# A gated attention and expert kernel: attention matrices in the output banks, 22 weight pieces split in later stages, one half-precision value for a token's number

## The chip, the cores and the metric

The kernel runs on one core of a Trainium2 chip. The metric is the device time of one execution in microseconds (us), the median over the runs. The engines of the core are TensorE (PE in the rows; its weight load is PEld), VectorE (DVE), ScalarE (ACT), GpSimd (POOL) and SyncE (SP), which issues most of the transfers. They run on their own and wait for one another through semaphores.

## The reference

Four residual steps over x, 32 x 64 rows of 512 (2,048 rows, 16 tiles of 128), cut to what matters here:

```python
x = x + tanh(g_xattn[0]) * L0_xattn(layernorm(x), ctx, ctx, ...)   # linear attention, 8 heads
x = x + tanh(g_ffn[0])   * L0_ffn(layernorm(x), ...)               # 4 streams, 50 Sinkhorn rounds
x = x + tanh(g_xattn[1]) * L1_xattn(layernorm(x), ctx, ctx)
x = x + tanh(g_ffn[1])   * L1_ffn(layernorm(x), ...)               # 16 experts, top 4, and a shared one

# L0_xattn, per batch of 64 channels x 512 positions
qh = softmax(Wq q, over the head's 64 channels) * SCALE
kh = softmax(Wk k, over the positions)
out = einsum('bhde,bhdn->bhen', einsum('bhdn,bhen->bhde', kh, Wv v), qh)
out = Wo out + bo;  out / norm(out) * g * sqrt(64)

# L1_ffn
topk_w, topk_idx = top_k(sigmoid(x @ gate_w.T) + bias, 4)
z = silu(x @ Wg[e].T) * (x @ Wu[e].T);  out = sum over e of cw[e] * z @ Wd[e].T   (+ the shared expert)
```

## The kernel before

The program is a row of stages, each a block of one instruction stream per engine; a block ends when all its engines have. The order inside is written by hand.

**The first stage** computes the attention of `L0_xattn` for the 16 tiles. Each tile t has eight steps s = 0 to 7, one for each half of the batch pair and each 128 columns; step number g = 8t + s. What an engine does in a step belongs to several elements of the pipeline, and the functions `tile(t, parity)` of the five streams list it:
- TensorE (lines 395 to 458): the query logits `pq` (L400, L402), the transposes of `ek` into the bank `tr` (L408), the key logits `pk` as a high and a low product, `wkh` and `wkl` (L414, L416), a part of the keys-and-values product (L376), the transposes of `pq_sb` into the same bank `tr` (L428). In step 4 comes the product of `g_sb` and `mt` (L441), the attention matrix; from step 5 to step 0 of the next tile the attention itself (`attend`, L388, into the bank `po` of the tile) and from step 5 to 7 the next tile's preparation (`prep`, `prep2`, `prep3`: L351, L358, L364, all in the bank `pm`).
- ACT: `ekT` (L516) out of `tr`, in step 3 `g_sb` (L521), `ek` (L527), `pT` (L533) out of `tr`, `eq` (L538), and parts of the next tile.
- DVE: the maximum `nmax` of the keys (L662), `mx` (L666) and `qs` (L681) of the queries, the sum `sumq` (L686) of what GpSimd has folded into `quarters`, its reciprocal `rq` (L688), and parts of the next tile (`sy`, `sctx`, L627). In step 5, between `mx` and `qs`, `rsk` and the two halves of `aT` (L670, L675): the attention matrices of the two batches, read from the bank `pm` and the bank `po` of the parity.
- GpSimd: `halves` and `quarters` of `eq` (L579, L583), `pq_sb` (L589), and in steps 0 to 5 one **piece** of the experts' weights: 128 x 512 values are split into a high part (`piece_hi`, L601) and a low part (`piece_lo`, L603). There are 17 rows of weights (16 and one more) with 6 pieces each, 102 in all, one row per tile; the seventeenth stands behind the last tile.
- SyncE: stores the two parts of each piece into `w_hi` and `w_lo` in DRAM and loads the next piece but one; there are two buffers.

**The norm stage** (from L803) scales each tile by its norm, adds it to x and takes the row statistics: in each tile `scaled` (L840), `bn_stats` (L783), the update of x (L845) and two small ones, all on DVE. **The logits stage** (L870) normalizes (`y2a`, L875), transposes and multiplies by a matrix of 24 columns. Then come the Sinkhorn rounds, the mixing of the streams and the second attention.

**The last stage** first decides the routing. For each of 16 x 4 choices m DVE writes `page_hot` (256 columns) and two `cell_hot` (128 columns each, L1934), and TensorE (`invert`, L1657) adds their product into a bank, from which the list of tokens in each expert's tiles is read. The two values are the token's number in its tile and the tile's number, as bfloat16. `mark` and `invert` run in groups of 16 (the last one in two of 8) between the tiles' normalization and the first six tiles of the shared expert; then `order_experts`, `values` and `tables` follow on DVE, and from their result SyncE loads the experts' weights and GpSimd gathers the tokens. Its gate, up and down products are L1709 and L1738.

Of the kernel before, what the change touches and what calls it, by code (L numbers as in the profile page):

```python
# [48 lines left out]
def flamingo_program(nc, x, ctx_kv, wq, wk, wv, wo, bo, rms_gain, gates, w24, base24, sig_gate, w_branch,  # L49
# [4 lines left out]
    ROWS, N = x.shape  # L54
# [24 lines left out]
    with ctx:  # L79
# [33 lines left out]
        PIECES = (GU + DN) // N  # L113
        w_hi = nc.dram_tensor("w_hi", [(E + 1) * P, GU + DN], f32).ap()
# [100 lines left out]
        with A:  # L215
# [57 lines left out]
            with nc.Block() as block:  # L273

                @block.sync
                def _(sp):
# [29 lines left out]
                    def load_piece(row, c):  # L306

                        source = wgu[row, c * N:(c + 1) * N] if c * N < GU else wd[row, c * N - GU:(c + 1) * N - GU]
                        sp.dma_start(piece[:, c % 2, :], source).then_inc(piece_loaded[c % 2], 16)

                    def pieces(t, parity):
# [4 lines left out]
                        for c in range(PIECES):  # L316
                            cols = slice(c * N, (c + 1) * N)
                            sp.wait_ge(piece_split, PIECES * t + c + 1 if fixed else sp.snap(PIECES * t + c + 1))
                            if not fixed:
                                sp.sem_inc(passed)  # L320
                            sp.dma_start(w_hi[row, cols], piece_hi[:, c % 2, :].bitcast(f32)).then_inc(piece_stored[c % 2], 16)
                            sp.dma_start(w_lo[row, cols], piece_lo[:, c % 2, :].bitcast(f32)).then_inc(piece_stored[c % 2], 16)
                            if c + 2 < PIECES:
                                load_piece(row, c + 2)
                            elif not fixed or t < E:
                                load_piece(after, c + 2 - PIECES)
                            if c == 3 and (not fixed or t < T - 2):
                                refill(t, parity)

                    load_piece(slice(0, P), 0)  # L330
                    load_piece(slice(0, P), 1)
# [3 lines left out]
                    for t in range(T - 2, E + 1):  # L335
                        pieces(t, t % 2)
                    for i in range(2):
                        sp.wait_ge(piece_stored[i], 32 * (PIECES // 2) * (E + 1))
# [4 lines left out]
                def _(pe):  # L343
                    pe.wait_ge(dma_w, NW)
                    def prep(t, parity):

                        pe.wait_ge(ctx_loaded[parity], 16 * (t // 2 + 1) if isinstance(t, int) else 8 * (t - parity) + 16)
                        at_least(pe, aT_ready, 2 * t - 2)
# [44 lines left out]
                    def tile(t, parity):  # L393
                        for s in range(8):
                            b, c = s % 2, s // 2
                            g, j = 8 * t + s, 2 * t + b
                            if real(t, s, 0):
# [5 lines left out]
                                                 start=False, stop=True).then_inc(qp_done, 1)  # L403
                            if real(t, s, 1):
# [6 lines left out]
                            if real(t, s, 0):  # L411
                                pe.wait_ge(sctx_ready, j + 1)
                                at_least(pe, ek_ready, g)
                                nc.tensor.matmul(pk[:, :], wkh[:, c * P:(c + 1) * P], sctx[:, parity, b, :],  # L414
                                                 start=True, stop=False)
# [15 lines left out]
                            if s == 4 and real(t, 0, 8):  # L431
# [42 lines left out]
                def _(act):  # L474
# [35 lines left out]
                    def tile(t, parity):  # L510
                        for s in range(8):
                            g = 8 * t + s
                            if real(t, s, 1):
# [4 lines left out]
                            if s == 3 and real(t, 0, 8):  # L518
                                at_least(act, g_done, 4 * t)
                                at_least(act, aT_done, t - 1)  # L520
                                nc.scalar.activation(g_sb[:, :], pg[:, :], ACT.Copy).then_inc(gsb_done, 1)  # L521
# [48 lines left out]
                def _(pool):  # L570
                    def tile(t, parity):
                        for s in range(8):
# [20 lines left out]
                            if s < PIECES and (not isinstance(t, int) or t <= E):  # L593
                                split_piece(t, s)

                    def split_piece(t, c):

                        at_least(pool, piece_loaded[c % 2], 16 * (PIECES // 2 * t + c // 2 + 1))
# [1603 lines left out]
```

## Time and profile before

| | us |
|---|---|
| median of 3 runs | 1572.24 (1568.49 to 1573.57) |
| the profiled execution | 1577.95 |
| its span | 1576.1 |
| first stage, to the start of the norm stage on DVE | 579.87 |
| norm stage on DVE, to the first `y2a` | 579.87 to 622.65 |
| TensorE busy | 1217.6 (77%) |
| DVE busy | 1021.4 (65%) |
| ACT busy | 758.5 (48%) |
| GpSimd busy | 773.8 (49%) |

A timeline lists instructions in order of time: start and duration in us, the engine, the line of the program, the operation, what is written from what, how many were merged into the row (x4), and in brackets for how long the engine had been idle before it and what released it. Starts on one engine can lie closer than a duration, since an instruction begins before the one ahead has ended. The list of waits adds up such idle times by who waited for whom.

### The profile page before, as it was taken

The numbers are of one execution on the slowest core, as the hardware profiler recorded it, in microseconds if no ns is written. First come the engines' busy times: TensorE is split into PE (matmuls) and PEld (weight loads), VectorE is DVE, ScalarE is ACT, GpSimd is POOL, SyncE is SP. The second block draws the span as 40 slices with busy tenths as digits, with TensorE's granted clock in tenths as the row PEclk, the third lists the DMA queues.
The fourth block names the chain that finished last, engine by engine and source line by source line (L and its number), as shares of the span: only waits on it lengthen the run. The fifth ranks groups of instructions, "written<-read, shape, count | busy, mean of one in ns | idle before, by whom it ended". The sixth has DMA issues, their size and how long they took to land. (4 is left out here: it accounts for less than half of the span.)

```text
span 1576.1 us, 30487 instructions
## 1 busy us (share of the span) xinstructions
PE 1217.6 (77%) x8230; PEld 940.0 (60%) x8231; DVE 1021.4 (65%) x2694; ACT 758.5 (48%) x1817; POOL 773.8 (49%) x832
## 2 busy tenths in 40 slices
PE   4789888899888855800059666687999999998997
PEld 3566666666666645800059533345787888776885
DVE  7877777777777638398977797887333333332338
ACT  4677777777777722377745222110233333333331
POOL 4798999998999940000046231001354554554440
PEclk9899999999999977555579776558899999999998
DMA  7344454554445430050000003104568698999977
GB/s 247 122 154 148 133 158 148 160 157 129 146 154 159 154 115 1 34 193 0 0 1 0 0 0 121 68 1 167 171 109 256 123 264 244 264 263 275 258 166 268
DMA packets 92026, 218.06 MB, mean 138 GB/s; under 512 B 15200, under 2 KB 15456, under 8 KB 87328
## 3 DMA queue, kind: packets, MB, share of 16 engines
q1 hardware_dynamic: 73440, 172.17, 31.9%
q0 software_dynamic: 18496, 44.78, 14.3%
q8 instruction: 45, 0.74, 0.2%
q14 instruction: 45, 0.37, 0.1%
HBM read 125.29 MB, written 91.62 MB: 138 GB/s over the span
## 5 line engine op out<-in xcount | busy, mean ns | idle before, releaser
L1592 POOL DMA_INDIRECT xg<-normed,token_of x79 | 77.6, 982 | 257.0 <-DVEq L2027 126.1
L2045 DVE TENSOR_TENSOR xt_lo<-bank,xt_hi 128x512 fp32r<-128x512 f32 x89 | 61.5, 691 | 174.7 <-ACT xt_hi L1843 174.7
L1599 POOL DMA_INDIRECT routed<-out_sb,comb x79 | 125.5, 1588 | 75.7 <-DMA routed<-out_sb,comb 54.6
L1709 PE MATMUL bank<-ring_hi,xt_hi 128*128 (+1 forms) x356 | 150.5, 423 | 15.3 <-SPq L1528 14.0
L662 DVE TENSOR_REDUCE nmax<-bank 128x1 f32<-128x512 f32 x128 | 88.2, 689 | 94.3 <-PE bank L416 94.1
L1709 PE MATMUL bank<-ring_hi,xt_lo 128*128 (+1 forms) x356 | 143.2, 402 | 0.0
L1709 PE MATMUL bank<-ring_lo,xt_hi 128*128 (+1 forms) x356 | 142.4, 400 | 0.0
L1825 ACT ACTIVATE silu<-bank 128x256 f32<-128x256 f32 x95 | 36.6, 385 | 210.7 <-PE bank L1709 210.6
L603 POOL TENSOR_TENSOR piece_lo<-piece,piece_hi 128x512 fp32r<-128x512 f32 x102 | 131.1, 1285 | 8.2
L589 POOL TENSOR_TENSOR pq_sb<-eq,rq 128x512 f32<-128x512 f32 x128 | 133.6, 1044 | 0.0
L1149 PE MATMUL bank<-pre,y 128*128 128x128 f32 x128 | 17.9, 285 | 142.0 <-DVE y L1208 142.0
L527 ACT ACTIVATE ek<-bank,nmax 128x512 f32<-128x512 f32 x128 | 88.0, 688 | 69.9 <-DVE nmax L662 68.4
L579 POOL TENSOR_TENSOR halves<-eq 128x256 f32<-128x256 f32 x128 | 99.7, 779 | 40.2 <-ACT eq L538 40.2
L2033 DVE TENSOR_TENSOR zs<-silu,bank 128x256 f32<-128x256 f32 x95 | 39.9, 420 | 114.5 <-ACT silu L1825 108.9
L1838 ACT ACTIVATE out_sb<-bank,slot_weight 128x512 f32<-128x512 f32 x79 | 54.4, 688 | 114.8 <-PE bank L1738 59.7
L408 PE MATMUL bank<-cst,ek 128*128 128x128 f32 x512 | 79.5, 279 | 29.6 <-ACT pT L533 23.2
L1149 PEld LDWEIGHTS bank<-pre,y 128*128 128x128 f32 x128 | 16.4, 200 | 142.1 <-DVE y L1208 142.1
L1169 POOL TENSOR_TENSOR pre<-cst,pp 128x512 f32<-128x512 f32 x16 | 16.8, 1051 | 164.1 <-SPq L1139 138.1
L408 PEld LDWEIGHTS bank<-cst,ek 128*128 128x128 f32 x512 | 61.8, 142 | 57.8 <-ACT ek L527 33.0
L516 ACT ACTIVATE ekT<-bank 128x512 f32<-128x512 f32 x128 | 76.0, 594 | 41.8 <-PE bank L408 39.8
L376 PE MATMUL bank<-ekT,ctxT 128*64 128x128 f32 x1024 | 85.5, 288 | 12.3 <-ACT g_sb L521 12.3
L601 POOL CAST piece_hi<-piece 128x512 fp32r<-128x512 f32 x102 | 81.5, 799 | 26.8 <-DMA piece<-in_wgu 24.8
(341 smaller groups left out, 3610.1 us busy)
## 6 DMA issues: line engine op xcount, KB each, us to landing
ring_hi<-w_hi SPq DMA_DIRECT2D x18, 1536.0 KB, 8.4
ring_lo<-w_lo SPq DMA_DIRECT2D x18, 1536.0 KB, 13.2
w_hi<-piece_hi SPq DMA_DIRECT2D x102, 256.0 KB, 2.1
w_lo<-piece_lo SPq DMA_DIRECT2D x102, 256.0 KB, 2.4
piece<-in_wgu SPq DMA_DIRECT2D x68, 256.0 KB, 3.6
piece<-in_wd SPq DMA_DIRECT2D x34, 256.0 KB, 3.0
routed<-zeros SPq DMA_DIRECT2D x34, 256.0 KB, 3.0
comb<-routed SPq DMA_DIRECT2D x32, 256.0 KB, 4.8
```

Of the source, the lines that this page charges most:

```text
L376: last = nc.tensor.matmul(pg[C * b:C * b + C, c * P:(c + 1) * P], ctxT[:, place, i, C * b:C * b + C], ekT[:, (2 * c + b) % 4, i, :], start ...
L408: last = nc.tensor.transpose(tr[:, i * P:(i + 1) * P], ek[:, (s - 1) % 2, i * P:(i + 1) * P], ident)
L516: nc.scalar.activation(ekT[:, (s - 1) % 4, :, :], tr[:, :].rearrange("p (i c) -> p i c", c=P), ACT.Copy).then_inc(ekT_ready, 1)
L527: nc.scalar.activation(ek[:, s % 2, :], pk[:, :], ACT.Exp, bias=nmax[:, s:s + 1], accum_out=sk[:, parity, s:s + 1]).then_inc(ek_ready, 1)
L579: nc.gpsimd.tensor_tensor(halves[:, :, :], e[:, :, 0:D // 2], e[:, :, D // 2:D], ALU.add).then_inc(half_summed, 1)
L589: nc.gpsimd.tensor_tensor(pq_sb[:, k, :].rearrange("p (h d) -> p h d", d=D), eq[:, k, :].rearrange("p (h d) -> p h d", d=D), rq[:, k, :].u ...
L601: nc.gpsimd.tensor_copy(piece_hi[:, c % 2, :], piece[:, c % 2, :]).then_inc(piece_high, 1)
L603: nc.gpsimd.tensor_tensor(piece_lo[:, c % 2, :], piece[:, c % 2, :], piece_hi[:, c % 2, :].bitcast(f32), ALU.subtract).then_inc(piece_spli ...
L662: nc.vector.tensor_reduce(nmax[:, s:s + 1], pk[:, :], AX, ALU.max, negate=True).then_inc(kmax_ready, 1)
L1592: G.indirect_dma_start(xg[:, j % 4, :], None, normed, bass.IndirectOffsetOnAxis(index, 0)).then_inc(xg_loaded[j % 4], 16)
L1599: G.indirect_dma_start(routed[a % 2], bass.IndirectOffsetOnAxis(row_to[:, a:a + 1], 0), out_sb[:, a % 3, :], None, compute_op=ALU.add).the ...
L1709: last = nc.tensor.matmul(gu_bank[n % 2][:, :].rearrange("p (r m i) -> p r m i", r=1, m=2), v[:, c, :], w[:, :, :, c, :], start=(c == 0 an ...
```

## The change

It has five parts.

1. The products that form the attention matrices (L441) go into the two `po` banks instead of `pm` and one `po`; the preparation of the next tile (L351) no longer waits for `aT_ready`. DVE forms `aT` in step 5 ahead of `mx` instead of behind it.
2. On TensorE the high product of the key logits goes ahead of the transposes of `ek` in steps 1 to 4; on ACT `g_sb` goes ahead of `ekT` in step 3.
3. Of each row of weight pieces the first stage splits five instead of six (`EARLY`), in steps 0 to 4 and for 16 rows.
4. The 16 pieces left and the six of the last row (`LATER`, 22 in all) are split in the next two stages by `store_later` and `split_later`: 12 in the norm stage and 10 in the logits stage, on SyncE and GpSimd, which had nothing to do there, each stage with buffers of its own.
5. In the last stage a token's number is one value in half precision (float16, up to 2,048), so `mark` writes one `cell_hot` for each choice and `invert` multiplies 128 instead of 256 columns; the four operations that put the two values together become one copy.

Three places where instructions stand in another row. The first is DVE in step 5 of the first stage, before:

```order
L662 TENSOR_REDUCE nmax<-bank 128x1 [waits kp_done]
L666 TENSOR_REDUCE mx<-bank 128x8 [waits qp_done]
L670 RECIPROCAL rsk<-sk 128x8 [waits ek_ready]
L675 TENSOR_TENSOR aT<-bank,rsk 128x256 [waits aT_done,dve_own]
L675 TENSOR_TENSOR aT<-bank,rsk 128x256
L681 TENSOR_TENSOR qs<-bank,mx 128x512 [waits eq_ready,dve_own]
```

and after:

```order
L684 TENSOR_REDUCE nmax<-bank 128x1 [waits kp_done]
L670 RECIPROCAL rsk<-sk 128x8 [waits ek_ready]
L675 TENSOR_TENSOR aT<-bank,rsk 128x256 [waits aT_done,dve_own]
L675 TENSOR_TENSOR aT<-bank,rsk 128x256
L691 TENSOR_REDUCE mx<-bank 128x8 [waits qp_done]
L695 TENSOR_TENSOR qs<-bank,mx 128x512 [waits eq_ready,dve_own]
```

`rsk` and `aT` have moved ahead of `mx`. The second is TensorE in step 4, before:

```order
L400 MATMUL bank<-wqh,sy 128x512 [waits qsub_done,sy_ready]
L402 MATMUL bank<-wql,sy 128x512
L408 MATMUL bank<-cst,ek 128x128 [waits pT_ready,ek_ready]
L408 MATMUL bank<-cst,ek 128x128 x3
L414 MATMUL bank<-sctx,wkh 128x512 [waits ek_ready,sctx_ready]
L416 MATMUL bank<-sctx,wkl 128x512
```

and after:

```order
L402 MATMUL bank<-wqh,sy 128x512 [waits qsub_done,sy_ready]
L404 MATMUL bank<-wql,sy 128x512
L410 MATMUL bank<-sctx,wkh 128x512 [waits ek_ready,sctx_ready]
L416 MATMUL bank<-cst,ek 128x128 [waits pT_ready,ek_ready]
L416 MATMUL bank<-cst,ek 128x128 x3
L425 MATMUL bank<-sctx,wkl 128x512
```

The product with `wkh` stands ahead of the transposes of `ek`, which wait for `pT`; the wait of the transposes itself is the same. The third is ACT in step 3, before:

```order
L516 ACTIVATE ekT<-bank 128x512 [waits g_done,ek_turned]
L521 ACTIVATE g_sb<-bank 128x512 [waits g_done]
L527 ACTIVATE ek,sk<-bank,nmax 128x512 [waits ek_turned,kmax_ready]
L533 ACTIVATE pT<-bank 128x512 [waits p_turned]
L538 ACTIVATE eq<-qs 128x512 [waits p_ready,qsub_done]
```

and after:

```order
L525 ACTIVATE g_sb<-bank 128x512 [waits g_done]
L529 ACTIVATE ekT<-bank 128x512 [waits g_done,ek_turned]
L536 ACTIVATE ek,sk<-bank,nmax 128x512 [waits ek_turned,kmax_ready]
L542 ACTIVATE pT<-bank 128x512 [waits p_turned]
L547 ACTIVATE eq<-qs 128x512 [waits p_ready,qsub_done]
```

`g_sb` and `ekT` have changed places.

The diff, cut to its core:

```diff
+        EARLY = PIECES - 1
+        LATER = [(r, PIECES - 1) for r in range(E)] + [(E, c) for c in range(PIECES)]
+        LATER_FIRST = 12
...
-                        for c in range(PIECES):
-                            cols = slice(c * N, (c + 1) * N)
+                        for c in range(EARLY):
+                            cols, place = slice(c * N, (c + 1) * N), (EARLY * parity + c) % 2
...
                     def prep(t, parity):
...
-                        at_least(pe, aT_ready, 2 * t - 2)
...
-                                        last = nc.tensor.matmul((pm, po[parity])[b][d:d + C, h // 2 * C:(h // 2 + 1) * C],
+                                        last = nc.tensor.matmul(po[(1 + parity + b) % 2][d:d + C, h // 2 * C:(h // 2 + 1) * C],
...
+        def store_later(sp, first, last, buffers):
...
+            load(first)
+            load(first + 1)
+            for q in range(first, last):
+                r, c = LATER[q]
+                row, cols = slice(r * P, r * P + P), slice(c * N, (c + 1) * N)
+                sp.wait_ge(piece_split, EARLY * T + q + 1)
+                for part, kept in ((buffers[1], w_hi), (buffers[2], w_lo)):
+                    sp.dma_start(kept[row, cols], part[:, q % 2, :].bitcast(f32)).then_inc(piece_stored[q % 2], 16)
+                if q + 2 < last:
+                    load(q + 2)
+            for i in range(2):
+                sp.wait_ge(piece_stored[i], 16 * (EARLY * T + last))
...
+        def split_later(pool, first, last, buffers):
+
+            source, high, low = buffers
+            for q in range(first, last):
+                k = EARLY * T + q
+                pool.wait_ge(piece_loaded[q % 2], 16 * (k // 2 + 1))
+                pool.wait_ge(piece_stored[q % 2], 32 * (k // 2))
+                nc.gpsimd.tensor_copy(high[:, q % 2, :], source[:, q % 2, :]).then_inc(piece_high, 1)
+                pool.wait_ge(piece_high, k + 1)
+                nc.gpsimd.tensor_tensor(low[:, q % 2, :], source[:, q % 2, :], high[:, q % 2, :].bitcast(f32),
+                                        ALU.subtract).then_inc(piece_split, 1)
...
-        page_hot = sb("page_hot", [P, HOT, PAGES], mybir.dt.bfloat16)
-        cell_hot = sb("cell_hot", [P, HOT, 2, P], mybir.dt.bfloat16)
+        page_hot = sb("page_hot", [P, HOT, PAGES], mybir.dt.float16)
+        cell_hot = sb("cell_hot", [P, HOT, P], mybir.dt.float16)
...
-                        for i in range(2):
-                            V.tensor_scalar(cell_hot[:, m % HOT, i, :], cells[:, :], cell[:, t, k:k + 1],
-                                            numbers[:, t, i:i + 1], ALU.is_equal, ALU.mult).then_inc(cells_hot, 1)
+                        V.tensor_scalar(cell_hot[:, m % HOT, :], cells[:, :], cell[:, t, k:k + 1],
+                                        numbers[:, t:t + 1], ALU.is_equal, ALU.mult).then_inc(cells_hot, 1)
```

## Rows read from the trace of the kernel before

**Rows 1.** Waits from 200 to 300 us: total, times, longest, in us.

```profile
PE bank L351 <- DVE aT L675: 4.5, 3, 1.5
...
PE bank L408 <- ACT pT L533: 2.8, 6, 0.5
...
PE bank L376 <- ACT g_sb L521: 2.4, 3, 0.8
```

**Rows 2.** Timeline of TensorE, steps 5 and 6 of a tile.

```profile
278.35 0.66 PE L428 MATMUL bank<-cst,pq_sb 128*128 128x128 f32 x4
280.52 0.66 PE L351 MATMUL bank<-cst,ct 128*128 128x128 f32 x4 [1.52 <-DVE aT L675]
281.11 1.09 PE L388 MATMUL bank<-pT,aT 128*64 128x128 f32 x16
...
284.28 0.65 PE L428 MATMUL bank<-cst,pq_sb 128*128 128x128 f32 x4
```

**Rows 3.** Timeline of GpSimd: step 1, step 5, step 1 of the next tile.

```profile
262.22 0.74 POOL L579 TENSOR_TENSOR halves<-eq 128x256 f32<-128x256 f32 x1 [0.29 <-ACT eq L538]
...
280.73 0.46 POOL L583 TENSOR_TENSOR quarters<-halves 128x128 f32<-128x128 f32 x1
...
295.57 0.74 POOL L579 TENSOR_TENSOR halves<-eq 128x256 f32<-128x256 f32 x1 [0.30 <-ACT eq L538]
```

**Rows 4.** Timeline of DVE, from the end of step 4 through step 5.

```profile
276.64 0.29 DVE L686 TENSOR_REDUCE sumq<-quarters 128x8 f32<-128x128 f32 x1 [0.23 <-POOL quarters L583]
...
278.68 0.67 DVE L666 TENSOR_REDUCE mx<-bank 128x8 f32<-128x512 f32 x1
...
279.71 0.76 DVE L675 TENSOR_TENSOR aT<-bank,rsk 128x256 f32<-128x256 f32 x2
280.39 0.68 DVE L681 TENSOR_TENSOR qs<-bank,mx 128x512 f32<-128x512 f32 x1
```

**Rows 5.** Timeline of ACT, step 6.

```profile
283.34 0.60 ACT L516 ACTIVATE ekT<-bank 128x512 f32<-128x512 f32 x1 [0.42 <-PE bank L408]
```

**Rows 6.** Timeline around the end of the first stage, three engines.

```profile
560.99 0.66 PE L428 MATMUL bank<-cst,pq_sb 128*128 128x128 f32 x4 [1.21 <-POOL pq_sb L589]
...
568.73 0.61 POOL L601 CAST piece_hi<-piece 128x512 fp32r<-128x512 f32 x1 [2.12 <-DMA piece<-in_wgu]
...
572.22 0.17 DVE L702 COPY ss<-bank 128x8 f32<-128x8 f32 x1 [7.74 <-PE bank L454]
...
574.64 0.61 POOL L601 CAST piece_hi<-piece 128x512 fp32r<-128x512 f32 x1 [2.00 <-DMA piece<-in_wd]
...
579.87 0.23 DVE L834 TENSOR_SCALAR ss<-ss 128x128 f32<-128x128 f32 x1 [7.48 <-PEq L273]
```

**Rows 7.** Timeline of DVE, the start of the logits stage.

```profile
622.65 1.00 DVE L875 TENSOR_SCALAR y2a<-x_all,mv,rstd 128x512 f32<-128x512 f32 x2 [0.54 <-PEq L803]
```

**Rows 8.** Line L845 in the whole span: durations in ns, smallest, median, largest.

```profile
L845 DVE SCALAR_TENSOR_TENSOR x_all<-scaled,gain,x_all x16: 730/734/752, 587.3 to 617.4; 128x512 f32 x10, 128x512 f32<-128x512 f32 x6
```

**Rows 9.** Timeline of GpSimd and DVE early in the first stage.

```profile
56.52 1.28 POOL L603 TENSOR_TENSOR piece_lo<-piece,piece_hi 128x512 fp32r<-128x512 f32 x1
56.71 1.12 DVE L189 TENSOR_TENSOR ln_tmp<-rstd 128x14 f32<-128x14 f32 x1
57.87 0.17 DVE L190 SCALAR_TENSOR_TENSOR ln_tmp<-ln_tmp 128x14 f32<-128x14 f32 x1
```

**Rows 10.** Timeline of DVE, the first group of 16 choices.

```profile
998.65 0.28 DVE L1931 TENSOR_SCALAR page_hot<-pages,page 128x256 bf16<-128x256 bf16 x1
998.86 0.53 DVE L1934 TENSOR_SCALAR cell_hot<-cells,cell,numbers 128x128 bf16<-128x128 bf16 x2
...
1008.93 0.53 DVE L1854 TENSOR_SCALAR out_sb<-x_all,mv,rstd 128x512 f32<-128x512 f32 x1
```

**Rows 11.** Timeline of TensorE, gate and up products after the third group.

```profile
1060.07 0.63 PE L1709 MATMUL bank<-ring_lo,front_hi 128*128 128x512 f32 x1
...
1063.03 0.39 PE L1709 MATMUL bank<-ring_hi,front_hi 128*128 128x512 f32 x1
```

More of the change, by code:

```diff
@@ L403, in tile @@
                                                  start=False, stop=True).then_inc(qp_done, 1)
+                            between = s in (1, 2, 3, 4)
+                            if real(t, s, 0) and between:
+                                pe.wait_ge(sctx_ready, j + 1)
+                                at_least(pe, ek_ready, g)
+                                nc.tensor.matmul(pk[:, :], wkh[:, c * P:(c + 1) * P], sctx[:, parity, b, :],
+                                                 start=True, stop=False)
                             if real(t, s, 1):
@@ L411, in tile @@
                             if real(t, s, 0):
[L412 to L415, printed above, removed]
+                                if not between:
+                                    pe.wait_ge(sctx_ready, j + 1)
+                                    at_least(pe, ek_ready, g)
+                                    nc.tensor.matmul(pk[:, :], wkh[:, c * P:(c + 1) * P], sctx[:, parity, b, :],
+                                                     start=True, stop=False)
                                 nc.tensor.matmul(pk[:, :], wkl[:, c * P:(c + 1) * P], sctx[:, parity, b, :],
@@ L512, in tile @@
                             g = 8 * t + s
+                            if s == 3 and real(t, 0, 8):
+                                at_least(act, g_done, 4 * t)
+                                at_least(act, aT_done, t - 1)
+                                nc.scalar.activation(g_sb[:, :], pg[:, :], ACT.Copy).then_inc(gsb_done, 1)
                             if real(t, s, 1):
@@ L663, in tile @@
                                                         negate=True).then_inc(kmax_ready, 1)
+                            if s == 5 and real(t, 0, 8):
+                                attention(t, parity)
+                            if real(t, s, 0):
                                 dve.wait_ge(qp_done, g + 1)
@@ L1743, in _ @@
                 pe.wait_ge(nothing_ready, 1)
-                nothing = cell_hot[:, 0:2, :, :].rearrange("p m a b -> p (m a b)")
-                nc.tensor.matmul(inverse_bank[:, :], nothing[:, 0:P], nothing, start=True, stop=False).then_inc(inverse_done, 1)
+                nothing = cell_hot[:, 0:2, :].rearrange("p m b -> p (m b)")
+                nc.tensor.matmul(inverse_bank[:, 0:2 * P], nothing[:, 0:P], nothing, start=True, stop=False).then_inc(inverse_done, 1)
                 SET = GROUP * TOPK
@@ L2008, in tables @@
                     dve.wait_ge(inverse_done, T * TOPK + 1)
[L2009 to L2017 removed]
+                    own.link(V.tensor_copy(slots_of[:, :, :], inverse_bank[:, 0:2 * P].rearrange("p (h b) -> p h b", b=P)))
                     V.sem_inc(inverse_ready)
```

121 lines of the change are left out of this document (64 added, 57 removed).

## The prediction

> **What bounds the kernel now.** I read the timeline of each engine over one token tile of the first stage, then the waits of that stage, then the timeline around its end, and last the timeline of the routing part of the final stage. The first stage is a pipeline in which no engine is full, so a share of busy time says little; what counts is which engine each idle stretch waits for. One tile takes 33.37 us (GpSimd's `halves` of one step stand at 262.22 and, a tile later, at 295.57 [rows 3]). TensorE waits for four things in a tile [rows 1]: 1.5 us for `aT` (DVE), 0.8 us for `g_sb` (ACT) and twice about 0.45 us for `pT` (ACT), which frees the transpose bank. In its row the stop before L351 is the plain one: the group before it ends at 279.0, L351 starts at 280.52 [rows 2].
>
> A second row limits the same stretch. GpSimd starts `halves` of step 1 at 262.22 after a wait of 0.29 us and from there has no idle time until the piece of step 5 is done [rows 3]. DVE's `sumq` of step 4, at 276.64, waits 0.23 us for the `quarters` of that row [rows 4]; DVE works in order, so `nmax`, `mx` and `aT` of step 5 stand behind it. So a tile is this chain: GpSimd for four steps (262.22 to 276.60), DVE from `sumq` to `aT` (276.64 to 280.47), TensorE without a gap from L351 to step 0 of the next tile, then DVE and ACT up to the next tile's `halves`. What the change speeds outside this chain is worth nothing; that is the rule for the sum.
>
> **Part 1, the attention matrices (16 tiles).** The halves of `aT`'s product move out of bank `pm`, so L351 (the next tile's transposes) no longer waits for DVE; and DVE forms `aT` ahead of `mx`. With `sumq` of step 4 where it is, `rsk` takes the place of `mx` at 278.68, and `aT` starts at 279.0 instead of 279.71: the pitch of `mx`, 0.71, is saved [rows 4]. TensorE runs L351 meanwhile (278.4 to 279.0) and starts L388 at about 279.8 instead of 281.11 [rows 2]: 1.3 us. Not all of this lasts. `mx` and `qs` of step 5 now stand behind `aT`, so `qs` still starts at 280.4 [rows 4], and ACT's row behind it (`eq`, `ctxT`, `e`, `ekT`) does not move: `ekT` starts at 283.34 after 0.42 us of idle time, so at 282.92 at the earliest [rows 5]. It frees the bank that L428 of step 6 fills 0.69 us later: 283.61 instead of 284.28 [rows 2]. From there TensorE is without gaps again. **0.67 us a tile** is left. It recurs in tiles 1 to 15: **10.1 us**. Bounds: 1.3 us a tile (19.5 us) if the wait at `ekT` closes in the next tile, and nothing if the row of GpSimd gives way by as much.
>
> **Part 2, the order on TensorE and ACT.** In steps 1 to 4 the product with `wkh` goes ahead of the transposes, and in step 3 `g_sb` is copied ahead of `ekT`. Together they take away most of the 0.8 and of two waits for `pT` [rows 1], some 1.6 us; `nmax` of step 4 comes 0.6 us sooner. But `sumq` of step 4 waits for GpSimd already (0.23 us, [rows 4]), and no row of GpSimd in steps 1 to 4 changes. I take **0**: the waits turn into a longer one of `sumq` for `quarters`. The cost side: where the transposes had not waited, they now start one product later (0.36 us from L400's row to the next), `ekT` and L428 with them; in step 1 I find 0.18 us of it left over, and ACT's row absorbs it by step 2. It decides only if this holds in all four steps, see the rivals.
>
> **Part 3, the pieces taken out of the first stage.** GpSimd splits 80 pieces there instead of 102. The 16 that leave the tiles are those of step 5, behind the last `quarters` that anybody waits for (280.73 [rows 3]): **0** for the pace, although GpSimd loses 2.4 us of work a tile. The six of row 16 are different: they stand behind the last tile. DVE's last copy of the attention is at 572.22 and the next stage starts at 579.87, because pieces are still cast at 574.64, each after a wait for its load [rows 6]. Without them the next stage starts after the copy and the change of block (0.5 us): 572.9, **7.0 us**. Ahead of that, L428 waits 1.21 us for `pq_sb`, which stands behind such a piece [rows 6]: gone, **1.3 us**.
>
> **Part 4, the pieces put into the norm and logits stages.** The norm stage runs on DVE without idle time, from 579.87 to 622.65, the change of block with it, 42.8 us [rows 6, 7]. Alone, with two buffers, two pieces take 5.9 us (casts of the same buffer at 568.73 and 574.64 [rows 6]): twelve need 3.1 us for the first load, 3.9 for the first two splits, five more rounds of 5.9 and 3 for the last stores, about 39.5 us: hidden. The ten in the logits stage need 34 us of its 42, also hidden, and there DVE waits for TensorE anyhow. What is not hidden is what GpSimd does to DVE. A DVE operation with two operands in SBUF and only 14 columns takes 0.17 us alone (57.87) and 1.12 us beside a piece's subtraction that began before it: it ends with it, at 57.8 [rows 9]. The norm stage has one such operation of 0.734 us in each tile, L845 [rows 8]. The one of GpSimd's two that is under way at a chance moment (1.27 and 0.61 us of each 2.95 us) costs (1.27² + 0.61²) / (2 × 2.95) = 0.34 us on the mean; GpSimd is at work for about 13 of the 16: **4.3 us** lost. Bounds: 0, if they fall into the gaps; 14 us, if all 13 meet the start of a subtraction (1.1 us each). I take the mean, since nothing locks the two rows to one another. In the logits stage TensorE's pitch hides it.
>
> For that the Trainium skill has a rule (SBUF — State Buffer, section Who interferes with whom): a DVE instruction with two SBUF inputs and a GpSimd instruction that reads SBUF exclude one another for a whole instruction, and the second to start blocks. Had they only shared the bandwidth, 0.27 us for each of the 13 would make 3.5 us in place of 4.3; the row at 56.71 agrees with the rule.
>
> **Part 5, one value for a token's number.** For each of 64 choices DVE writes `page_hot` and two `cell_hot`. Sixteen of them take 998.65 to 1008.93, 0.643 us each, of which `page_hot` is 0.21 [rows 10]: a `cell_hot` is 0.215 us. One goes. TensorE needs 0.61 us for its two products of 256 columns at the granted 1.2 GHz there, half of that for 128 columns, so it keeps up with 0.43. Three groups of 16 lie bare on DVE's row: 48 × 0.215 = 10.3 us. The last 16 are cut by `zs` of tile 1, and behind them TensorE's gate and up products of tile 2 would end later than DVE: 2.8 us of 3.4 are left. The four combining operations at the end become one copy, hidden behind TensorE. Beside them stands a loss: of the twelve products behind the third group the first six take 0.63 us each at 1.2 GHz, the later ones 0.39 [rows 11]; if less work ahead of them keeps the clock down for all of them, that is 6 × 0.24 = 1.4 us. I take 0.6 of it. **12.5 us**; bounds 11 and 14. The rest of the last stage follows from the order of the experts, which comes out of this row, so it shifts as a whole.
>
> **Sum.** 10.1 + 0 + 8.3 − 4.3 + 12.5 = 26.6 us. The profiled execution took 1577.95 us (span 1576.1) and would take 1551.3; the median of the runs is 5.7 us below it, so the forecast is 1572.2 − 26.6 = **1545.6 us**, and with the bounds of parts 1, 4 and 5 (each seldom at its end) 1538 to 1552.
>
> **Rivals.**
> A, the attention stage follows TensorE: the 1.3 us last, and more of part 2's 1.6 comes through, since GpSimd's cast in step 3 collides with `sy` and may come first. For it: the waits of [rows 1] are 3.9 us a tile. Against it: `sumq`'s wait. At 1.3 us a tile 1536 us.
> B, GpSimd's four steps are all that counts and `aT`'s gain is lost at step 6: no gain a tile, 1572.2 − 16.5 = 1556.
> C, the norm stage is stretched by the full 14 us: 1545.6 + 9.7 = 1555. For it: how closely L189 follows the subtraction [rows 9]; against it: a chance phase.
> D, **slower**: the product ahead of the transposes delays `ekT` and L428 by its 0.36 us in each of steps 1 to 4, TensorE's queue behind L428 with it. It decides once ACT's copy of `ekT`, and not `pT`, is what L428 waits for in all of them. Price 4 × 0.36 × 16 = 23 us, and part 1's 10 go too: 1545.6 + 33 = 1579. Against it: in steps 2 and 4 the transposes wait for `pT` anyhow [rows 1].
> E, the change does not do what it says: a `cell_hot` of the other type takes twice as long. 1545.6 + 14 = 1559.
> F, B, C and E in part together: 1569.
>
> **Chances.** Forecast 0.48, A 0.13, B 0.15, C 0.10, D 0.06, E 0.04, F 0.04. The range 1534 to 1559 leaves out D, F and the part of A below it, under 0.2. A measurement of this kernel can tell about 0.3% (4.7 us) from no change: faster by more 0.90 (the forecast, A, B, C, E), within it 0.04 (F), slower 0.06 (D).
>
> **What would show it.** In the profile after: TensorE's wait for `aT` below 1 us and now before L388; L428 of step 6 with a wait of about 0.6 us; a tile of 32.7 us; DVE's `sumq` of steps 4 and 5 with longer waits for `quarters`; the norm stage begun 0.5 us after the last `ss` copy, 47 us long and with L845 well over 0.734 us on the mean; 0.43 us for each choice. It is wrong if the tile stays at 33.4 or falls below 32.2, if the stage of the norm ends with SyncE and GpSimd and not with DVE, or if TensorE's clock falls in the first stage.

## The result, and the profile after

| | median us | lowest to highest | profiled span us |
|---|---|---|---|
| before | 1572.9 | 1568.5 to 1577.1 | 1576.1 |
| changed | 1551.4 | 1547.1 to 1554.4 | 1551.7 |

The changed kernel takes 0.9857 of the time before (95% interval 0.9832 to 0.9881): 21.5 us less, where 26.6 were forecast. The forecast of 1545.6 us is 5.8 us too low; its range holds the result.

First the pace of the first stage. ScalarE copies `g_sb` once in each of the 16 tiles. The view of that tile in the whole span gives its durations in ns (smallest, median, largest) and the start of the first and the last; before and after:

```profile
L521 ACT ACTIVATE g_sb<-bank x16: 579/591/591, 70.6 to 562.2; 128x512 f32<-128x512 f32 x16
```

```profile
L525 ACT ACTIVATE g_sb<-bank x16: 569/574/617, 69.5 to 548.8; 128x512 f32<-128x512 f32 x16
```

From first to last it took 491.6 us and takes 479.3. In the loop a tile now takes 32.49 or 32.71 us by turns, 32.6 in the mean, where it took 33.37 [rows 3].

The waits from 200 to 300 us after the change (total, times, longest). They answer to [rows 1]: the waits for `g_sb` and `pT` are gone, and TensorE waits for `aT` not ahead of the transposes of `ct` but at the attention product, three times and 2.6 us in all. In place of the others it waits three times a tile ahead of L437, the transposes of `pq_sb` that need the bank which `ekT` empties:

```profile
PE bank L437 <- issue: 5.2, 9, 0.8
...
PE bank L390 <- DVE aT L675: 2.6, 3, 1.1
```

Before, this wait came once a tile:

```profile
PE bank L428 <- issue: 1.8, 3, 0.6
```

The timeline of TensorE and DVE at step 5 after the change (start, duration, in brackets the idle time ahead of it), in answer to [rows 2] and [rows 4]:

```profile
273.47 0.60 PE L353 MATMUL bank<-cst,ct 128*128 128x128 f32 x4
...
274.00 0.76 DVE L675 TENSOR_TENSOR aT<-bank,rsk 128x256 f32<-128x256 f32 x2
...
274.67 0.68 DVE L691 TENSOR_REDUCE mx<-bank 128x8 f32<-128x512 f32 x1
274.81 1.09 PE L390 MATMUL bank<-pT,aT 128*64 128x128 f32 x16 [0.73 <-DVE aT L675]
...
277.83 0.58 ACT L529 ACTIVATE ekT<-bank 128x512 f32<-128x512 f32 x1
...
278.52 0.63 PE L437 MATMUL bank<-cst,pq_sb 128*128 128x128 f32 x4 [0.47 <-issue]
```

`aT` stands ahead of `mx`, L353 has run by the time DVE forms it, and L437 of step 6 follows `ekT` by 0.69 us. Before, that distance stood only in step 2 (`ekT` at 266.77, L428 at 267.46); in step 6 it was 0.94 and no wait.

The norm stage is where the change costs time. It begins 0.5 us after the last `ss` copy, as predicted, but lasts from 561.02 to 611.89, 50.9 us instead of 42.8 [rows 6, 7]. The timeline of GpSimd and DVE in it:

```profile
573.44 1.27 POOL L839 TENSOR_TENSOR later_a<-later_a 128x512 fp32r<-128x512 f32 x1
573.47 1.25 DVE L806 TENSOR_SCALAR mv<-moments 128x2 f32<-128x2 f32 x1
...
577.06 1.28 POOL L839 TENSOR_TENSOR later_a<-later_a 128x512 fp32r<-128x512 f32 x1
577.52 1.37 DVE L901 SCALAR_TENSOR_TENSOR x_all<-scaled,gain,x_all 128x512 f32<-128x512 f32 x1
...
611.89 1.00 DVE L940 TENSOR_SCALAR y2a<-x_all,mv,rstd 128x512 f32<-128x512 f32 x2 [0.54 <-PEq L851]
```

An instruction on two columns, L806, takes 1.25 us beside a subtraction of GpSimd that began just before it. The costliest groups of DVE in the norm stage (busy us, mean ns of one), before:

```profile
L840 DVE TENSOR_TENSOR scaled<-o_all,bank 128x512 f32<-128x512 f32 x16 | 10.6, 664 | 3.0 <-PE bank L823 3.0
L845 DVE SCALAR_TENSOR_TENSOR x_all<-scaled,gain,x_all 128x512 f32 x10 | 7.3, 733 | 0.0
...
L845 DVE SCALAR_TENSOR_TENSOR x_all<-scaled,gain,x_all 128x512 f32<-128x512 f32 x6 | 4.4, 737 | 0.0
...
L792 DVE TENSOR_SCALAR mv<-moments 128x2 f32 x10 | 1.6, 160 | 0.0
L792 DVE TENSOR_SCALAR mv<-moments 128x2 f32<-128x2 f32 x6 | 1.0, 164 | 0.1
...
L191 DVE SCALAR_TENSOR_TENSOR r_all<-ln_tmp,r_all 128x128 f32<-128x128 f32 x3 | 0.9, 292 | 0.1
L190 DVE SCALAR_TENSOR_TENSOR ln_tmp<-ln_tmp,ss 128x128 f32<-128x128 f32 x3 | 0.9, 292 | 0.1
```

and after:

```profile
L896 DVE TENSOR_TENSOR scaled<-o_all,bank 128x512 f32<-128x512 f32 x16 | 10.5, 657 | 2.9 <-PE bank L879 2.8
L901 DVE SCALAR_TENSOR_TENSOR x_all<-scaled,gain,x_all 128x512 f32 x10 | 9.1, 907 | 0.0
...
L901 DVE SCALAR_TENSOR_TENSOR x_all<-scaled,gain,x_all 128x512 f32<-128x512 f32 x6 | 5.4, 901 | 0.0
...
L806 DVE TENSOR_SCALAR mv<-moments 128x2 f32 x10 | 4.3, 434 | 0.0
...
L806 DVE TENSOR_SCALAR mv<-moments 128x2 f32<-128x2 f32 x6 | 2.3, 390 | 0.1
L194 DVE SCALAR_TENSOR_TENSOR r_all<-ln_tmp,r_all 128x128 f32<-128x128 f32 x3 | 1.9, 631 | 0.1
L193 DVE SCALAR_TENSOR_TENSOR ln_tmp<-ln_tmp,ss 128x128 f32<-128x128 f32 x3 | 1.2, 394 | 0.1
```

The update of `x_all` grew by 14.5 − 11.7 = 2.8 us, `mv` by 6.6 − 2.6 = 4.0 and the two lines of `rsqrt` by 3.1 − 1.8 = 1.3: the 8.1 us by which the stage grew. `scaled`, with one operand in a PSUM bank, did not grow.

The last stage. From the first `page_hot` to the last the 64 choices took 998.7 to 1079.2 and take 989.8 to 1057.0, 13.3 us less. But DVE now runs into a wait behind them:

```profile
1057.23 0.30 DVE L1998 TENSOR_SCALAR cell_hot<-cells,cell,numbers 128x128 f16<-128x128 f16 x1
...
1059.34 0.42 DVE L2089 TENSOR_TENSOR zs<-silu,bank 128x256 f32<-128x256 f32 x1 [1.81 <-ACT silu L1890]
...
1060.53 0.75 DVE L2110 SCALAR_TENSOR_TENSOR x_all<-bank,tanh_g,x_all 128x512 f32<-128x512 f32 x1 [0.43 <-PE bank L1803]
```

so the first gather, at 1077.6 instead of 1097.5, comes 20.6 us after the last `page_hot` and not 18.3 as before. The lower clock that the prediction allowed for behind the third group is there too: nine of its twelve gate and up products take 0.63 us where five did, with a granted clock of 0.54 from 1041 to 1045 us, and the twelve take 5.1 us instead of 4.2.

**Where the gain is along the span**, before minus after: 13.4 us at the last `g_sb`, 18.9 at the start of the norm stage, 10.8 at its end, 9.2 where the last stage begins, 19.9 at its first gather, 20.5 at the first expert's output. Over the 79 outputs of the experts it moves between 19.9 and 24.1. The profiled spans differ by 24.4 us and the medians by 21.5; between two executions of one program e11 shows a difference in this stretch that is larger than the 3 us between.

### The profile page after: what moved, and what is told of

Same layout as the page of the kernel before. It is cut to its first block and busy times, and to the rows that moved or that the text cites. A ratio compares the mean times of both kernels' runs of the same rounds, so it can differ in the third digit from the quotient of the medians.

```text
span 1551.7 us, 30254 instructions
## 1 busy us (share of the span) xinstructions
PE 1213.8 (78%) x8231; PEld 946.6 (61%) x8231; DVE 1018.9 (66%) x2627; ACT 757.1 (49%) x1817; POOL 776.7 (50%) x831
## 5 line engine op out<-in xcount | busy, mean ns | idle before, releaser
L588 POOL TENSOR_TENSOR halves<-eq 128x256 f32<-128x256 f32 x128 | 105.9, 827 | 58.8 <-ACT eq L547 58.7
L613 POOL TENSOR_TENSOR piece_lo<-piece,piece_hi 128x512 fp32r<-128x512 f32 x80 | 104.2, 1303 | 6.4
L437 PE MATMUL bank<-cst,pq_sb 128*128 128x128 f32 x512 | 82.6, 284 | 26.7 <-issue 25.9
L695 DVE TENSOR_TENSOR qs<-bank,mx 128x512 f32<-128x512 f32 x128 | 88.5, 692 | 5.5
L547 ACT ACTIVATE eq<-qs 128x512 f32<-128x512 f32 x128 | 80.8, 631 | 23.2 <-DVE qs L695 18.9
L691 DVE TENSOR_REDUCE mx<-bank 128x8 f32<-128x512 f32 x128 | 87.1, 680 | 0.0
```

The lines of the kernel that those rows point to most:

```text
L437: last = nc.tensor.transpose(tr[:, h * P:(h + 1) * P], pq_sb[:, (s - 3) % 4, h * P:(h + 1) * P], ident)
L547: nc.scalar.activation(eq[:, s % 4, :], qs[:, s % 2, :], ACT.Exp).then_inc(eq_ready, 1)
L588: nc.gpsimd.tensor_tensor(halves[:, :, :], e[:, :, 0:D // 2], e[:, :, D // 2:D], ALU.add).then_inc(half_summed, 1)
L613: nc.gpsimd.tensor_tensor(piece_lo[:, place, :], piece[:, place, :], piece_hi[:, place, :].bitcast(f32), ALU.subtract).then_inc(piece_spli ...
L691: maxima = own.mark(nc.vector.tensor_reduce(mx[:, s % 2, :], logits, AX, ALU.max))
L695: nc.vector.tensor_tensor(qs[:, s % 2, :].rearrange("p (h d) -> p h d", d=D), logits, mx[:, s % 2, :].unsqueeze(2).broadcast_to([P, HEADS, ...
```

## Experiments

Each of the three groups of runs has the kernel before beside it (medians 1574.2 us for e1 to e4, 1573.3 for e5 to e8 and 1571.9 for e9 to e12). The medians move by some 3 us from run to run, so small effects are read in the traces, by the tile, by the stretch from the first to the last `g_sb` and by the length of the norm stage.

**e1: the token's number in two parts again.** One of the lines undone:

```diff
-                        V.tensor_scalar(cell_hot[:, m % HOT, :], cells[:, :], cell[:, t, k:k + 1],
-                                        numbers[:, t:t + 1], ALU.is_equal, ALU.mult).then_inc(cells_hot, 1)
+                        for i in range(2):
+                            V.tensor_scalar(cell_hot[:, m % HOT, i, :], cells[:, :], cell[:, t, k:k + 1],
+                                            numbers[:, t, i:i + 1], ALU.is_equal, ALU.mult).then_inc(cells_hot, 1)
```

> The changed kernel with a token's number again as two bf16 values (two cell_hot instructions per choice, matmuls of 256 columns, the sum with the factor 128 afterwards); the rest as changed. Theory 1 (the 64 instructions saved run from the first page_hot to the last, 63 x 0.213 = 13.4 us, but 2.2 us of it go back at the ring's end, where VectorE now waits 1.81 + 0.43 us for ScalarE's silu): page_hot pitch back from about 1.05 us a choice to 1.26, no such wait, time 1551.4 + 11.2 = 1562.6. Theory 2 (the prediction's 12.5, nothing given back): 1563.9, and page_hot to the first gather is then also 2 us longer than in the changed kernel. The first gather's distance to the last page_hot tells: 20.6 us in the changed kernel, 18.3 before.

1565.8 us (0.9936 of before, 0.9920 to 0.9952), 14.4 us over the changed kernel. In the trace `page_hot` runs from 989.3 to 1070.3 us, 13.8 us longer, and the first gather (1088.9) follows 18.6 us behind it. The waits of the changed kernel are gone; `zs` follows at once:

```profile
1070.53 0.53 DVE L1999 TENSOR_SCALAR cell_hot<-cells,cell,numbers 128x128 bf16<-128x128 bf16 x2
1070.98 0.41 DVE L2098 TENSOR_TENSOR zs<-silu,bank 128x256 f32<-128x256 f32 x1
```

Theory 1's mechanism is right: 13.8 gained, 2.0 given back, 11.8 us. The median alone would not have told it from theory 2.

**e2: all pieces in the first stage again** (`EARLY = PIECES`, the six of row 16 behind the last tile, no pieces later).

> The changed kernel with all 102 weight pieces split in the first stage again, six in each tile and six in the tail, none in the norm and logits stages; banks, order and numbers as changed. Theory 1 (the 7.3 us that the tail gained are all given back by the 8.1 us that the norm stage got longer): time within 1 us of the changed kernel, 1550.6; norm stage 42.8 us, norm stage begins 7.3 us later. Theory 2 (the prediction's terms, 8.3 gained in the tail and 4.3 lost in the norm stage): 1555.4. Theory 3 (the sixth piece of a tile also slows the tiles, some of the 0.77 us a tile belongs to it): tile period above 32.6 us, up to 33.4, time up to 1562.

1551.7 us, the changed kernel's time. The timeline shows the old gap ahead of the norm stage, with a piece still to be split when the last `ss` is copied:

```profile
561.13 0.17 DVE L712 COPY ss<-bank 128x8 f32<-128x8 f32 x1 [8.77 <-PE bank L460]
561.68 0.61 POOL L607 CAST piece_hi<-piece 128x512 fp32r<-128x512 f32 x1 [1.81 <-DMA piece<-in_wd]
...
566.92 0.23 DVE L844 TENSOR_SCALAR ss<-ss 128x128 f32<-128x128 f32 x1 [5.63 <-PEq L273]
```

The norm stage begins 5.9 us later than in the changed kernel and takes 42.8 us, so it ends 2.2 us earlier (609.7 against 611.9). First to last `g_sb` is 479.6 us: the sixth piece costs a tile nothing. So theory 1 in the time: the change of the pieces as a whole brought nothing.

**e3: six pieces in each tile, the last row's six in the logits stage, none in the norm stage.** This takes the one half of the move that paid and leaves the other:

```diff
-        EARLY = PIECES - 1
-        LATER = [(r, PIECES - 1) for r in range(E)] + [(E, c) for c in range(PIECES)]
-        LATER_FIRST = 12
+        EARLY = PIECES
+        LATER = [(E, c) for c in range(PIECES)]
...
```

> The changed kernel with six pieces in each of the 16 tiles, the six pieces of the last weight row in the logits stage, and none in the norm stage. Theory 1 (GpSimd's pieces stretch the norm stage by 0.67 us each, cost nothing in the tiles and nothing in the logits stage): norm stage 42.8 us, tile 32.6 us, time 1551.4 - 8.1 = 1543.3. Theory 2 (a sixth piece costs the tile 0.1 us, since GpSimd is then 41 us busier in the loop): tile 32.7, time 1545. Theory 3 (the norm stage was stretched by TensorE's lower clock, 0.58 there, not by GpSimd): norm stage about 50 us, time 1551.

1545.4 us (0.981, 0.9791 to 0.983). Norm stage 42.7 us, first to last `g_sb` 479.1 us, norm stage 0.5 us after the last `ss`. Theory 1. In theory 3, TensorE's clock, the longer stage would have to show as waits for TensorE; it does not: the granted clock over the stage was 0.66 after the change and 0.78 before, but DVE waited for TensorE 2.8 us in it and 3.0 before. In the groups of e3's norm stage `x_all`'s update and `mv` are back at their old durations (busy us, mean ns):

```profile
L892 DVE SCALAR_TENSOR_TENSOR x_all<-scaled,gain,x_all 128x512 f32 x10 | 7.3, 732 | 0.0
...
L805 DVE TENSOR_SCALAR mv<-moments 128x2 f32 x10 | 1.6, 159 | 0.0
```

**e4: the attention matrices back in `pm` and `po[parity]`**, with the wait ahead of `prep`; order as changed.

```diff
+                        at_least(pe, aT_ready, 2 * t - 2)
                         at_least(pe, kv_copied, t)
...
-                                        last = nc.tensor.matmul(po[(1 + parity + b) % 2][d:d + C, h // 2 * C:(h // 2 + 1) * C],
+                                        last = nc.tensor.matmul((pm, po[parity])[b][d:d + C, h // 2 * C:(h // 2 + 1) * C],
...
```

> The changed kernel with the attention matrices again through bank pm (first half) and po[parity] (second), and the wait for aT ahead of prep; the order of wkh, g_sb and attention() as changed. Theory 1 (the banks made the gain of the tile, 0.77 us): tile 33.4 us, TensorE waits at prep for aT some 1.5 us a tile, time 1551.4 + 11.5 = 1562.9. Theory 2 (the place of attention() ahead of mx made most of it, since aT is written 0.7 us earlier then): tile 32.7 to 32.9, time 1553 to 1556.

1551.6 us: as the changed kernel. Tile 32.68 us in the mean, first to last `g_sb` 480.4. The wait for `aT` is back (5.0 us in four tiles from 200 to 330 us, 1.5 at most), and costs 0.07 us a tile. Theory 1 was wrong; the length of this wait on TensorE is no measure of what its end brings.

**e5: the old order of `wkh` and `g_sb`**, banks and `aT` as changed.

> The changed kernel with the old order on TensorE and ScalarE: the product with wkh behind the transposes in every step, g_sb copied behind ekT in step 3. Theory 1 (as in the prediction, part 2 is worth 0; the tile's gain comes from aT formed ahead of mx): tile 32.6 to 32.7 us, time within 2 us of the changed kernel, 1551.4. Theory 2 (the order makes the 0.7 us that the banks did not make): tile 33.3 us, time 1562.

1551.4 us, tile 32.68. Theory 1. The waits for `g_sb` and `pT` are back, as long as before, and cost 0.07 us a tile too. TensorE's waits in four tiles, 200 to 330 us:

```profile
PE bank L410 <- ACT pT L535: 3.7, 8, 0.5
PE bank L378 <- ACT g_sb L523: 3.2, 4, 0.8
```

**e6: `attention()` behind `mx` again**, the rest as changed.

```diff
-                            if s == 5 and real(t, 0, 8):
-                                attention(t, parity)
                             if real(t, s, 0):
                                 ...
                                 maxima = own.mark(nc.vector.tensor_reduce(mx[:, s % 2, :], logits, AX, ALU.max))
+                            if s == 5 and real(t, 0, 8):
+                                attention(t, parity)
```

> The changed kernel with attention() behind mx on VectorE, as before; banks, wkh and g_sb as changed. Theory 1 (forming aT 0.71 us earlier is what the tile gained): tile 33.3 us, TensorE waits 0.7 us longer for aT at the attention product, time 1551.4 + 10.5 = 1562. Theory 2 (the order of wkh and g_sb is what the tile gained): tile 32.6 us, time 1551.4.

1554.4 us, tile 32.74 in the mean, first to last `g_sb` 480.9. TensorE waits 1.6 us a tile for `aT` at the product. Neither theory: this undoing costs 0.1 us a tile, hardly more than the other two.

**e7: the kernel before, with `attention()` ahead of `mx` and nothing else.**

> The kernel before with one edit: attention() ahead of mx on VectorE. Nothing else of the change. Theory 1 (aT's place makes the tile's gain by itself): tile 32.7 us instead of 33.37, time 1574.2 - 10 = 1564. Theory 2 (it needs the order of wkh and g_sb, or the banks, beside it): tile 33.2 to 33.4 us, time 1572 to 1574.

1566.6 us (0.9958, 0.9940 to 0.9976), tile 32.77. Theory 1: four lines moved on one engine give 0.60 of the 0.77 us. First to last `g_sb` goes from 491.6 to 482.6, and the norm stage begins 8.9 us earlier (570.95); the medians differ by 6.7:

```profile
L521 ACT ACTIVATE g_sb<-bank x16: 580/591/591, 70.7 to 553.3; 128x512 f32<-128x512 f32 x16
```

**e10: only the order of `wkh` and `g_sb`** of the tile's three edits, i.e. e4 and e6 together; pieces and numbers as changed.

> The changed kernel with the attention matrices as before in both respects (banks pm and po[parity], attention() behind mx), so of the tile's edits only the order of wkh and g_sb is left. Theory 1 (aT's place and the banks can stand in for one another, but one of them is needed): tile 33.2 to 33.4 us, TensorE waits 1.5 us a tile for aT ahead of the transposes of ct. Theory 2 (the order of wkh and g_sb stands in for them too, the loop is then held by another row): tile 32.8 us. Time 1551.4 + 15 x (tile - 32.60).

1574.3 us (1.0006, 0.9984 to 1.0029), although pieces and numbers are as changed. The tile takes 33.2 or 34.7 us, 34.1 in the mean, 0.7 **more** than before; first to last `g_sb` 499.3:

```profile
L526 ACT ACTIVATE g_sb<-bank x16: 573/576/617, 69.0 to 568.3; 128x512 f32<-128x512 f32 x16
```

Neither theory foresaw a loss, and the trace shows what it is: TensorE's clock. TensorE waits for `aT` ahead of the transposes of `ct` (7.1 us in four tiles). In seven tiles the granted clock falls after this wait, and the 16 attention products take up to 1.98 us; in the other tiles they take 1.09, as in the kernel before and in the changed one. A long tile and the short one behind it:

```profile
213.97 0.93 PE L354 MATMUL bank<-cst,ct 128*128 128x128 f32 x4 [1.76 <-DVE aT L676]
214.83 1.98 PE L391 MATMUL bank<-pT,aT 128*64 128x128 f32 x16
...
248.70 0.66 PE L354 MATMUL bank<-cst,ct 128*128 128x128 f32 x4 [1.78 <-DVE aT L676]
249.29 1.09 PE L391 MATMUL bank<-pT,aT 128*64 128x128 f32 x16
```

The windows of 3 us around them have granted clocks of 0.54 and 1.00 (busy us of PE, PEld, DVE, ACT and POOL, each with its number of instructions, then clock, DMA share and GB/s):

```profile
214.00:217.00 3.00, 3.00 (x21) 2.34 (x22) 1.96 (x4) 1.82 (x4) 2.84 (x5) 0.54 0.78 241
```

```profile
248.70:251.70 3.00, 3.00 (x28) 2.34 (x28) 1.99 (x4) 2.00 (x5) 2.84 (x5) 1.00 0.78 241
```

From L354 to the first product with `wkh` (L411) the long tile takes 16.36 us and the short one 14.81: 1.55 us, the whole difference of the tiles. Each of the seven slow groups of products stands in one of the seven tiles of 34.7 us. So the edit itself leaves 33.2 us, 0.2 less than before and what theory 1 said, and the clock adds 1.55 us in seven tiles. The wait was as long in the tile in which the clock held (1.78) as in the one in which it fell (1.76); why it fell in some and not in others stays open.

**The tile in one table**, from e4 to e7 and e10 (B banks, A `aT` ahead of `mx`, O order; mean us of a tile in the loop):

| none | A | O | O+B | O+A | A+B | all |
|---|---|---|---|---|---|---|
| 33.37 | 32.77 | 33.2, or 34.7 at the lower clock | 32.74 | 32.68 | 32.68 | 32.6 |

With O, either of A and B is worth some 0.5 us where the clock stays up, and the second of them 0.1. B alone wasn't tried.

**e8: the twelve pieces of the norm stage loaded and stored, but not split.**

```diff
+            if not split:
+                for part in (high, low):
+                    nc.gpsimd.memset(part[:, :, :].bitcast(f32), 0.0).then_inc(cleared, 1)
+                pool.wait_ge(cleared, 2)
...
+                if not split:
+                    pool.sem_inc(piece_high)
+                    pool.sem_inc(piece_split)
+                    continue
```

> The changed kernel, but the twelve pieces of the norm stage are loaded and their (cleared) buffers stored without being split: all DMA transfers stay, GpSimd's 24 instructions go (so the last piece of the first twelve experts' down weights is not split). Theory 1 (GpSimd's instructions hold VectorE up): norm stage 42.8 us or up to 1 us more for the two memsets, x_all's update 0.734 us and mv 0.16 us in all tiles, time 1543.3. Theory 2 (the traffic of 12 x 3 transfers through SBUF slows VectorE): norm stage near 50 us, update 0.90 us in the mean, time 1551.

1546.4 us. Norm stage 44.3 us; `mv` and the update of `x_all` are undisturbed (0.159 and 0.732 us in the mean) beside the same 36 transfers. Theory 1: it is GpSimd's instructions, not the traffic. The 1.5 us over 42.8 are the two memsets, which hold up the first two instructions of DVE:

```profile
557.05 1.92 POOL L835 MEMSET later_a<- 128x1024 f32 x2 [11.88 <-POOLq L276]
557.09 0.99 DVE L899 TENSOR_SCALAR ss<-ss 128x128 f32<-128x128 f32 x1 [0.33 <-PEq L276]
558.11 0.93 DVE L188 TENSOR_SCALAR r_all<-ss 128x128 int32<-128x128 int32 x1
559.08 0.23 DVE L189 TENSOR_SCALAR r_all<-r_all 128x128 int32<-128x128 int32 x1
```

**e9: as e3, the last six pieces in the norm stage.**

> As e3 (six pieces in each tile), but the six pieces of the last weight row are split in the norm stage instead of the logits stage. Theory 1 (each piece in the norm stage costs 8.1/12 = 0.67 us of it, through the mv and x_all instructions that begin beside it): norm stage 42.7 + 4.0 = 46.7 us, time 1545.4 + 4.0 = 1549.4. Theory 2 (as sized in the prediction, by x_all's update alone: 0.34 us a tile over the half of the stage, 6 or 7 tiles): norm stage 45 us, time 1547.6.

1545.3 us. Norm stage 45.3 us, 2.6 over 42.7: 0.43 us a piece where twelve cost 0.67 each. Nearer to theory 2 in size, but not by its reason: `mv` is stretched here as well (mean 312 ns of ten). How many instructions of DVE meet a piece depends on how the two rows fall; a price per piece isn't a constant. In the same rounds e3's kernel (e12, below) takes 1542.6 us: 2.7 us for the 2.6 of the stage.

```profile
L900 DVE SCALAR_TENSOR_TENSOR x_all<-scaled,gain,x_all 128x512 f32<-128x512 f32 x6 | 5.4, 898 | 0.0
...
L805 DVE TENSOR_SCALAR mv<-moments 128x2 f32 x10 | 3.1, 312 | 0.0
```

**e11 and e12: the changed kernel and the kernel of e3 in the same rounds.**

> The changed kernel as it is, on the chip and in the rounds of e12. 1551.4 us as before; if a granted clock of 0.50 at the end of the first stage was chance (the 64 attention products took 5.84 us there, 3.71 in e3), the profile has it in some executions and not in others.

> The kernel of e3 once more, beside the changed kernel in the same rounds. Theory 1 (the norm stage's 8.1 us come back): 6 to 8 us under e11. Theory 2 (e3's lead came from the clock in its tail and from the last stage's waits): within 3 us of e11.

1550.1 us (0.9863, 0.9832 to 0.9895) and 1542.6 us (0.9801, 0.9771 to 0.9831): e12 is 7.5 us faster, with norm stages of 51.2 and 42.9 us. e3's kernel beats both.

e11 is the same program as the changed kernel, and its profile differs in two places. The 64 attention products behind the last tile took 5.84 us in the one, 5.38 in the other and 3.71 in e8, whose first stage is the same code too; in the windows over 550 to 556 us the granted clock was 0.50, 0.72 and 1.00. In the kernel before these products took 5.16. The rows in this order:

```profile
550.00:556.00 6.00, 4.97 (x68) 4.82 (x70) 0.76 (x2) 0.00 (x0) 0.00 (x0) 0.50 0.01 3
```

```profile
550.00:556.00 6.00, 5.08 (x68) 4.97 (x62) 0.76 (x2) 0.00 (x0) 0.00 (x0) 0.72 0.01 3
```

```profile
550.00:556.00 6.00, 4.18 (x69) 3.97 (x69) 0.31 (x1) 1.27 (x2) 0.00 (x0) 1.00 0.01 3
```

And from the first to the last output of the experts one took 393.2 us, the other 398.9. Differences of 2 us in the one place and 6 in the other come without any edit.

## Why the prediction was right, and where not

**Part 1, the attention matrices: size nearly right, cause misplaced.** Forecast 0.67 us a tile, measured 0.77. The steps by which L353 no longer waits, and `ekT` and the next L437 set the rest, stand in the timeline. But the text gave the gain to banks and place together, for the wait they remove. By the runs the place alone gives 0.60 (e7), and in the changed kernel each edit can be taken back for 0.1 us (e4, e6). I read one chain where several seem to be of nearly equal length; which one holds the tile in each case no run separates.

**Part 2, the order: 0 was right.** Beside the other two edits it is worth 0.07 us (e5). Without them a tile takes 0.2 us less than before where the clock stays up and 1.3 more in the seven tiles where it falls (e10). Rival D, slower by `ekT` and L428, is not what e10 shows. That delay is real but small: TensorE waits 0.84 and 0.47 us a tile ahead of these transposes where it waited 0.61, and the waits for `g_sb` and `pT`, 1.6 us a tile, are gone. The loss in e10 is the clock, which the prediction named only as a sign of being wrong.

**Part 3, the pieces out of the first stage: right in kind, the size less certain.** 8.3 us forecast. Pace 0 is confirmed by e2 and e3 (479.6 and 479.1 us with six pieces a tile), and the norm stage begins 0.5 us after the last `ss`. In e2 the pieces set that begin, at 566.92 us. It is 5.9 us earlier in the changed kernel, whose 64 last attention products took 5.84 us, and 8.0 earlier in e3 (558.88), where they took 3.71. At that point the sum stood at 18.4 us and the trace at 18.9, and this is partly luck: e2, which has parts 1 and 2 but not 3, begins its norm stage 13.0 us ahead of the kernel before, where 10.1 were forecast, and 5.9 are left for part 3, where 8.3 stood.

**Part 4, the pieces in the norm stage: the term that failed.** Forecast −4.3 us, measured −8.1, within the bound of 14. The pieces are hidden as worked out (the last ends at 602.1, DVE's row at 611.4), the mechanism is right (e8, e3), and the formula's 4.3 us was too much for the line it was applied to: x_all's update lost 2.8 us. The error is the step "The norm stage has one such operation": `mv`, 0.16 us long, went uncounted, and it alone lost 4.0 us; `rsqrt` lost 1.3, in operations that have two operands in SBUF like the one counted. How long an instruction is hardly matters for what it loses: it pays what is left of the other's. For this the Trainium skill (SBUF — State Buffer, section Who interferes with whom) has a second half that the prediction didn't use: besides instructions with two SBUF inputs, `copy`, `cast` and `tensor_scalar` can enter modes that use both port pairs, under conditions on their operands, and then exclude GpSimd. The trace agrees: 1.25 us for `mv` beside 0.15 alone, and 0.99 beside a memset of GpSimd where 0.23 is usual (e8). The 0.27 us that the prediction sets for shared bandwidth comes from no row.

**Part 5, one value for a number: right.** Forecast 12.5 us with bounds 11 and 14; by the trace 13.3 at `page_hot`, 2.3 given back, 11.0; by e1 11.8. Behind the last choices DVE waits 1.81 us for ScalarE's `silu` and 0.43 for a product, more than the 0.6 us that the prediction left uncovered there; the lower clock, taken at 0.6 us, made the twelve products 0.9 us longer.

**The sum.** With part 4 at −8.1 in place of −4.3 the forecast would have been 1549.4, 2 us from the result. The verdict "faster" rested on parts 1, 3 and 5, and these held. Of the rivals, C named the right stage with too high a price (14 us) and by `x_all`'s update alone.

**The signs.** The wait for `aT` is 0.73 or 1.15 us by turns and stands at the attention product, L437 of step 6 waits 0.47 us, a choice takes 0.42 us, and `sumq` of step 4 waits 0.28 to 0.96 us where it waited 0.22. `sumq` of step 5 should have waited longer too and waits no more, where it waited 0.15. The norm stage took 50.9 us and not 47.

## What to carry to other kernels

Work moved to an idle GpSimd is free only if DVE isn't the engine that sets that stage: count every DVE instruction that can be held up, the shortest too, since each pays the rest of GpSimd's instruction. Here twelve pieces cost 8 us in the DVE-bound norm stage, while sixteen in the tiles (e3) and six or ten in the TensorE-bound logits stage cost nothing that can be told from chance. And a removed wait can be worth far less than its length: test each edit alone and each one undone, since two edits can stand in for one another. Where a run is slower than its waits explain, look at the granted clock tile by tile before the order is blamed: e10's loss is in it.

## What was not expected of the hardware

A DVE instruction on 128x2 values went from 0.15 to 1.25 us beside a subtraction on GpSimd, and one on 128x128 values from 0.23 to 0.99 beside a memset that reads nothing. Thirty-six transfers at a DMA share of 0.63 left DVE's times unchanged (e8). The clock that TensorE was granted behind the last tile differed between executions of the same instructions from 0.50 to 1.00 and moved 64 products by 2.1 us. In e10 it fell to 0.54 over 3 us behind a wait of 1.76 us in the middle of a busy loop, in seven tiles, and did not fall in another behind 1.78 us.
